# Second self-attention of a two-layer block: first half's projections and rotations moved into the last quarter of the cross-attention, softmax sums taken as extra value columns, and a new order of work

### Which function is being tuned?

```python
def _L1_attn_ref(x, Wq, Wk, Wv, Wo):            # x: 32 x 32 x 256, 16 heads of 16
    Q, K, V = (proj(Wq), proj(Wk), proj(Wv))
    Q = _apply_rope(Q, cos, sin)                # pairs (2i, 2i+1) rotated by position
    K = _apply_rope(K, cos, sin)
    scores = jnp.einsum('bhnd,bhmd->bhnm', Q, K) / jnp.sqrt(jnp.asarray(d_k, x.dtype))
    scores = jnp.where(causal, scores, -jnp.inf)
    attn = jax.nn.softmax(scores, axis=-1)
    out = jnp.einsum('bhnm,bhmd->bhnd', attn, V)
    out = out.transpose(0, 2, 1, 3).reshape(B, N, D)
    return jnp.einsum('oi,bni->bno', Wo, out)

...
x = x + _L1_xattn_ref(_layernorm(x), ctx_1024, ...)     # 8 heads of 64, 257 keys
x = x + _L1_attn_ref(_layernorm(x), Wq, Wk, Wv, Wo)
x = x + _L1_ffn_ref(_layernorm(x), ...)                 # 4 experts
```

### What does the change do?

- The key and query projections of stage e's first half run inside steps 29 and 30 of stage d, with their copies on ScalarE in steps 30 and 31; the rotation of those keys stands in VectorE's steps 31 and 32 of stage d, that of the queries and VectorE's share of the spreading between stage d's last step and its last residual addition. ScalarE's share of the spreading stands ahead of its copies of the last heads.
- The value rows get four more columns per group of heads, which mark the head. So the product with the unnormalised exponentials gives each head's sum beside its output. VectorE divides the output (128x256) by the sums instead of summing and dividing the probabilities (128x512).
- The value product is turned round: the transposed probabilities (32 columns) are the stationary operand and the 68 value columns move. Its output has rows on the partitions, so it is transposed once more (`turn_att`), and ScalarE copies that.
- The order of stage e is new: only four value projections stand ahead of the first scores; the first 16 keep-warm matmuls are gone, the second 16 stay ahead of the second half's scores; the first half's value products and output projections are spread over both halves.
- Tiles move in the arena, and the layer norm's second half uses banks 4 and 5.

The diff, cut to its core:

```diff
-        LN_BANKS = ((0, 1, 2, 3), (4, 5, 6, 7), (4, 5, 6, 7), (0, 1, 2, 3), (6, 7, 6, 7), (4, 5, 6, 7))
+        LN_BANKS = ((0, 1, 2, 3), (4, 5, 6, 7), (4, 5, 6, 7), (0, 1, 2, 3), (6, 7, 4, 5), (4, 5, 6, 7))
...
-        KX_AT, VX_AT = {1: (0, 8192), 4: (10256, 0)}, {1: (26000, 12288), 4: (18448, 4112)}
+        KX_AT, VX_AT = {1: (0, 8192), 4: (10256, 0)}, {1: (26000, 12288), 4: (30752, 4112)}
+        VW = {1: QH * HD, 4: QH * HD + QH}
...
-        VX_COPIED = {1: (4, 6), 4: (5, 6)}
+        VX_COPIED = {1: (4, 6), 4: (7, 8)}
+        e_att, e_inv = [small[:, 512 + D * s:512 + D * s + D] for s in range(2)], small[:, 256:256 + G * H]
...
+        def pe_project_in_e(pe, c, n, o):
+
+            j, m = 1 - c // 2, c % 2
+            for kk in range(DT):
+                i = pe.matmul(o, w_e(j)[:, kk, m * P:m * P + P], zT[:, kk, n * HALF:n * HALF + HALF],
+                              start=(kk == 0), stop=(kk == DT - 1))
+            i.then_inc(self_sems[4]["proj"], 1)
...
+            def values(g):
+
+                pe.wait_ge(q["turned"], g + 1)
+                if g % 4 == 0:
+                    pe.wait_ge(q["vx"], VX_COPIED[4][g // 4])
+                if g >= 2:
+                    pe.wait_ge(a_norm, G + g - 1)
+                for m in range(NQ):
+                    for b in range(BG):
+                        i = pe.matmul(bank[6 + g % 2][b * L:b * L + L, m * VW[4]:m * VW[4] + VW[4]],
+                                      pT[g % 2][:, m, b * L:b * L + L], Vx[g // 4][:, g % 4 * BG + b, m, :],
+                                      start=True, stop=True)
+                i.then_inc(q["av"], 1)
+
+            def turn_att(g):
+
+                pe.wait_ge(a_norm, G + g + 1)
+                pe.wait_ge(q["lowered"], 6 + 2 * (g % 4 // 2))
+                if g >= 4:
+                    pe.wait_ge(q["added"], g - 3)
+                for m in range(DT):
+                    i = pe.transpose(bank[g % 4][:, 256 + m * P:256 + m * P + P], e_att[g % 2][:, m * P:m * P + P], ident)
+                i.then_inc(a_attturn, 1)
+
+            def project(g):
+
+                pe.wait_ge(q["y"], g + 1)
+                for kk in range(DT):
+                    i = pe.matmul(bank[g % 4][:, 0:D], yT[:, kk, g * P:g * P + P], w_e(3)[:, kk, :], start=(kk == 0),
+                                  stop=(kk == DT - 1))
+                i.then_inc(q["out"], 1)
+
+            for g in range(4):
+                if g == 2:
+                    pe.wait_ge(d_x, G)
+                values_in(g)
+            scores(0)
+            scores(1)
+            pe.wait_ge(q["v_out"], 2)
+            pe_turn_z(pe, 4, 1)
+            scores(2)
+            scores(3)
+            pe_wait_zT(pe, 4, 1)
+            pe.wait_ge(q["v_out"], 4)
+            for c in range(4):
+                pe_project_in_e(pe, c, 1, bank[(6, 7, 4, 5)[c]][:, :])
+            pe.wait_ge(q["k_out"], 4)
+            for g in range(4, G):
+                if g == 6:
+                    pe.wait_ge(q["q_out"], 4)
+                values_in(g)
+            turn(0)
+            turn(1)
+            values(0)
+            turn(2)
+            values(1)
+            turn(3)
+            pe.wait_ge(q["lowered"], 4)
+            pe_keep_warm(pe, WARM_ROPE, 3)
+            for g in range(4, G):
+                scores(g)
+            values(2)
+            turn(4)
+            values(3)
+            turn_att(0)
+            turn(5)
+            turn_att(1)
+            project(0)
+            for g in range(4, G):
+                values(g)
+                turn_att(g - 2)
+                project(g - 3)
+                if g < 6:
+                    turn(g + 2)
+            for g in (6, 7):
+                turn_att(g)
+                project(g - 1)
+            project(7)
+
...
+        def act_keys_queries_e(act, c, n, o):
+
+            q = self_sems[4]
+            act.wait_ge(q["proj"], 4 * n + c + 1)
+            dst = (kT_of[4], qT_of[4])[c // 2]
+            act.activation(dst[:, c % 2, n * HALF:n * HALF + HALF], o, ACT.Copy).then_inc(q[("k_out", "q_out")[c // 2]], 1)
...
+                act.activation(S[:, g, :], S[:, g, :], ACT.Exp, scale=HD ** -0.5).then_inc(q["probs"], 1)
+
+            def turned(g):
+
+                act_turned(act, 4, g)
+
+            def att_out(g):
+
+                act.wait_ge(a_attturn, G + g + 1)
+                act.activation(yT_of[4][:, :, g * P:g * P + P],
+                               bank[g % 4][:, 256:512].rearrange("p (k t) -> p k t", k=DT), ACT.Copy).then_inc(q["y"], 1)
+
+            for g in range(4):
+                values_in(g)
+            act_zT(act, 4, 1)
             for g in range(4):
                 exps(g)
...
+            for c in range(4):
+                act_keys_queries_e(act, c, 1, bank[(6, 7, 4, 5)[c]][:, :])
+            for g in range(4, G):
+                values_in(g)
+            turned(0)
             act.wait_ge(q["rope"], 12)
             act_spread_keys(act, 4, 0, 1)
...
+            for g in range(1, 4):
+                turned(g)
+            exps(4)
+            exps(5)
+            turned(4)
+            exps(6)
+            att_out(0)
+            turned(5)
+            att_out(1)
+            exps(7)
+            for g in range(6, G):
+                att_out(g - 4)
+                turned(g)
+            for g in range(4, G):
+                att_out(g)
 
...
+            for half in range(2):
+                pool.tensor_copy(Vx_of[4][half][:, :, :, QH * HD:].rearrange("p b m h -> p (b m) h"),
+                                 const[:, None, C_BATCH:C_BATCH + QH].broadcast_to([P, B // 2 * NQ, QH])
+                                 ).then_inc(q["vx"], 1)
+            pool.wait_ge(q["vx"], 6)
...
+        def dve_rope_swap(dve, t, n):
+
+            for m in range(DT):
+                i = dve.stream_shuffle(rot[:, m, :], t[:, m, n * HALF:n * HALF + HALF], ROPE_SWAP)
+            link(dve, i)
+
+        def dve_rope_scale(dve, t, n):
+
+            cos, sin = (const[:, None, c:c + L].broadcast_to([P, B // 2, L]) for c in (C_COS, C_SIN))
+            for m in range(DT):
+                r = rot[:, m, :].rearrange("p (b j) -> p b j", j=L)
+                dve.tensor_tensor(r, r, sin, ALU.mult)
+                i = dve.tensor_tensor(halves(t, m, n), halves(t, m, n), cos, ALU.mult)
+            link(dve, i)
+
+        def dve_rope_add(dve, t, n):
+
+            q = self_sems[4]
+            for m in range(DT):
+                c = slice(n * HALF, n * HALF + HALF)
+                dve.tensor_tensor(t[:, m, c], t[:, m, c], rot[:, m, :], ALU.add).then_inc(q["rope"], 2)
+            dve.wait_ge(q["rope"], 8 * n + (4 if t is kT_of[4] else 8))
+
+        def dve_rope_queries(dve, n):
+
+            dve.wait_ge(self_sems[4]["q_out"], 2 * n + 2)
+            for part in (dve_rope_swap, dve_rope_scale, dve_rope_add):
+                part(dve, qT_of[4], n)
...
             def normalize(g):
 
...
+                dve.wait_ge(q["av"], g + 1)
+                if g >= 2:
+                    dve.wait_ge(a_attturn, G + g - 1)
+                av = bank[6 + g % 2][:, 0:NQ * VW[4]].rearrange("p (m c) -> p m c", m=NQ)
+                inv = e_inv[:, g * H:g * H + H].rearrange("p (m h) -> p m h", m=NQ)
+                link(dve, dve.reciprocal(inv, av[:, :, QH * HD:]))
+                dve.tensor_tensor(e_att[g % 2].rearrange("p (m h d) -> p m h d", m=NQ, h=QH),
+                                  av[:, :, 0:QH * HD].rearrange("p m (h d) -> p m h d", h=QH),
+                                  inv[:, :, :, None].broadcast_to([P, NQ, QH, HD]), ALU.mult).then_inc(a_norm, 1)
+
+            lower(0)
+            dve_zT(dve, 4, 1)
+            for g in range(1, 4):
                 lower(g)
...
+            dve.wait_ge(q["k_out"], 4)
+            for part in (dve_rope_swap, dve_rope_scale, dve_rope_add):
+                part(dve, kT_of[4], 1)
+            dve_rope_queries(dve, 1)
+            normalize(0)
+            normalize(1)
+            for g in range(4, G):
+                lower(g)
+            normalize(2)
+            normalize(3)
+            dve_residual(dve, 4, 0)
+            for g in range(4, G):
+                dve_residual(dve, 4, g - 3)
                 normalize(g)
...
+            for g in range(5, G):
                 dve_residual(dve, 4, g)
...
+                elif u == 5 and q == 3:
+                    wait_weights(pe, 4)
+                    pe_wait_zT(pe, 4, 0)
+                    for c in range(2):
+                        pe_project_in_e(pe, c, 0, bank[6 + c][:, :])
+                elif u == 6 and q == 3:
+                    pe.wait_ge(self_sems[4]["k_out"], 2)
+                    for c in range(2):
+                        pe_project_in_e(pe, 2 + c, 0, bank[6 + c][:, :])
                 elif u == 7 and q >= 1:
                     if q < 3:
                         pe.wait_ge(d_qk_act, 4 * (q + 2))
                     else:
-                        pe_wait_zT(pe, 4, 0)
```

(135 more changed lines are left out.)

### What did one profiled run look like?

The page is one execution under the profiler, slowest core; times in us unless marked ns, Lnnn a source line. Parts: engine busy times, 40 slices in busy tenths (PEclk is TensorE's granted clock), DMA queues, the critical chain, the costliest instruction groups (busy, mean ns, idle before and its releaser), DMA issues.

```text
span 916.9 us, 13956 instructions
## 1 busy us (share of the span) xinstructions
PE 816.4 (89%) x5470; PEld 663.0 (72%) x5470; DVE 608.4 (66%) x1100; ACT 388.0 (42%) x716; POOL 297.0 (32%) x242
## 2 busy tenths in 40 slices
PE   6989245889789999996899999989979999999998
PEld 4556134664578888885798989877657589898988
DVE  6454999759778888854465656646875293939391
ACT  3323524223267677651665555734323440404040
POOL 5000596003541121122565555652400522323210
PEclk9989667689999999998999999999997999999999
DMA  8940000058169999927143333200002201111001
GB/s 346 419 170 1 0 1 1 1 209 341 54 211 346 336 326 349 329 64 257 46 163 116 116 115 116 93 1 27 1 2 85 99 1 47 46 46 47 1 1 47
DMA packets 23587, 114.11 MB, mean 124 GB/s; under 512 B 2497, under 2 KB 9953, under 8 KB 11745
## 3 DMA queue, kind: packets, MB, share of 16 engines
q1 hardware_dynamic: 20450, 109.02, 31.4%
q0 software_dynamic: 3072, 4.20, 2.3%
HBM read 107.97 MB, written 5.24 MB: 123 GB/s over the span
## 4 chain that ended last, share of the span: by engine, by line
PE 71%; DVE 20%; ACT 3%; issue 3%; POOL 1%; DMA 1%; ACTq 0%; DVEq 0%; POOLq 0%
PE psum L135 36%; PE psum L1515 6%; DVE arena L947 4%; PE psum L1217 3%; PE psum L560 3%; DVE arena L946 2%; DVE f_hT_hi L2012 2%; PE psum L1551 2%; PE psum L631 2%; PE psum L1561 2%; PE psum L1879 2%; PE psum L276 2%; PE psum L1527 1%; PE psum L1202 1%; DVE arena L1344 1%
## 5 line engine op out<-in xcount | busy, mean ns | idle before, releaser
L1317 DVE TENSOR_TENSOR we_lo<-arena,we_hi 128x1024 fp32r<-128x1024 f32 x80 | 96.1, 1219 | 21.7 <-ACT we_hi L1268 21.7
L1973 ACT ACTIVATE arena<-psum,bcol 128x512 f32<-128x512 f32 x64 | 44.0, 689 | 114.4 <-PE psum L135 88.3
L1268 ACT ACTIVATE we_hi<-arena 128x1024 fp32r<-128x1024 f32 x80 | 80.8, 1056 | 0.0
L135 PE MATMUL psum<-f_w_lo,f_hT_hi 128*128 128x256 f32 x256 | 72.5, 283 | 0.0
L135 PE MATMUL psum<-f_w_hi,f_hT_hi 128*128 128x256 f32 x256 | 72.5, 283 | 0.0
L135 PE MATMUL psum<-f_w_hi,f_hT_lo 128*128 128x256 f32 x256 | 72.5, 283 | 0.0
L1864 POOL CAST f_w_hi<-arena 128x2048 fp32r<-128x2048 f32 x8 | 16.0, 1996 | 167.8 <-PE psum L135 60.1
L276 PE MATMUL psum<-const 128*128 128x256 f32 x160 | 44.6, 446 | 26.1 <-DVE arena L947 21.4
L1442 POOL DMA_INDIRECT acc_rows<-w_even,arena x16 | 25.6, 1598 | 127.9 <-DMA acc_rows<-w_even,arena 98.4
L1515 PE MATMUL psum<-arena 128*128 128x257 f32 x256 | 62.5, 387 | 1.0 <-DVE arena L1721 0.9
L276 PEld LDWEIGHTS psum<-const 128*128 128x128 f32 x160 | 36.1, 229 | 34.0 <-issue 18.2
(11 more groups left out here) (280 smaller groups left out, 2241.5 us busy)
## 6 DMA issues: line engine op xcount, KB each, us to landing
arena<-in_ctxT SPq DMA_DIRECT2D x16, 1028.0 KB, 9.0
arena<-in_ctx SPq DMA_DIRECT2D x16, 1024.0 KB
arena<-in_we_g SPq DMA_DIRECT2D x16, 1024.0 KB, 7.3
arena<-in_we_u SPq DMA_DIRECT2D x16, 1024.0 KB, 10.0
arena<-in_we_d SPq DMA_DIRECT2D x16, 1024.0 KB, 5.0
arena<-in_f_w SPq DMA_DIRECT2D x8, 1024.0 KB, 4.8
arena<-in_ctx_last SPq DMA_DIRECT2D x8, 512.0 KB
w_odd<-in_w SPq DMA_DIRECT2D x1, 2048.0 KB, 21.5
```

The costliest lines, as they stand in the source:

```text
L135: r = pe.matmul(o, lhsT[i][at_l], rhs[j][at_r], start=(start and n == 0), stop=(stop and n == 2))
L1268: act.activation(we_part(we_hi[e % 2], i), we_part(we[e % 3], i), ACT.Copy).then_inc(c_whi, 1)
L1317: dve.tensor_tensor(we_part(we_lo[e % 3], i), we_part(we[e % 3], i), we_part(we_hi[e % 2], i).bitcast(F32), ALU.subtract).then_inc(c_wlo, 1)
L1973: act.activation(f_tmp[c % 2], bank[c % 4][:, :], ACT.Gelu, bias=bcol[:, K_BE1 + e * 8 + m:K_BE1 + e * 8 + m + 1]).then_inc(f_gel, 1)
```

### How fast was the old version?

| | before |
|---|---|
| median of 3 executions | 918.68 us (918.37 to 919.04) |
| profiled execution: its time, its span | 918.67 us, 916.9 us |
| TensorE matmul busy | 816.4 us, 89% of the span |
| VectorE busy | 608.4 us, 66% |
| ScalarE busy | 388.0 us, 42% |
| GpSimd busy | 297.0 us, 32% |
| TensorE busy in 571 to 604 us (last quarter of stage d) | 32.23 of 33.00 us, granted clock 1.00 |
| TensorE busy in 668 to 690 us (second half of stage e) | 15.71 of 22.00 us, granted clock 0.85 |
| TensorE busy in 690 to 707.5 us (end of stage e) | 15.32 of 17.50 us, granted clock 0.80 |

### What was predicted before the run?

The prediction took stage e to be bound by engines taking turns before the first scores, and its tail by waits on VectorE's division. Sum: 918.7 - 8.6 (first scores) - 3 (tail) = 907.1 us; forecast 907, range 902 to 913.

### Faster or slower?

The kernel now needs 1.2% less time.

The changed kernel takes 906.69 us (median of 4 executions, 905.73 to 912.78) against 918.86 us: ratio 0.9876, 95% interval 0.9827 to 0.9924. The profiled execution took 905.78 us with a span of 903.8 us, 13.1 less than before.

A forecast was written before the change was run, and what follows sets the result against it.

The forecast's parts named there:

- The first scores: Start of stage e: first scores at 637.1 us instead of 645.7, only four value projections ahead, a gain of 8.6 us.
- The stall at stage d's end: Keys' rotation on VectorE ahead of the last low part: stage d's end slips 4.2 us more.
- The projections only move: End of stage d: TensorE is already busy there, so the projections' 7.03 us make stage d end that much later.
- The second half keeps the gain: Second half of stage e: keeps its 7.07 us of keep-warm matmuls and should keep the 8.6 us gain.
- The tail: Keep-warm matmuls' end to next layer norm's transposes: 27.5 us becomes 24 to 25 with VectorE's division off the loop, 3 less.
- The strongest way to the other side: TensorE idles some 5 us at stage d's end, its clock stays low through the tail: 921 us; slower given 0.04.

### Why was the prediction right in time and incomplete in its causes?

All times below are taken over the stretch from the layer norm's transposes in step 28 of stage d to those ahead of stage f: 110.4 us before, 96.9 with the change (95.2 in another execution of it). The tail is its last part, from the second half's first scores on.

The main cause of the shorter time, as far as the runs undo it, is the new place of the layer norm's second half: in the kernel before, the first half's rotation started behind its transposes and copies. With the first half's projections and rotations put back behind stage d, putting these transposes and copies back as well made the first scores 5.2 us later and the stretch 7.3 us longer. The other large part is the tail, 5.6 us shorter with VectorE's division taken out from between exponential and transpose.

- **The time.** 907 us was forecast, 906.69 us measured; that they are so close is luck. The terms of the sum were off and partly made up for each other: 8.6 us were forecast for the first scores and 6.9 us came (8.5 in the other execution); nothing was forecast for the way from there to the second half's first scores and 1.0 us came; 3 us were forecast for the tail and 5.6 us came. That is 11.6 us forecast, 13.5 us in the stretch and 12.2 us between the medians. The executions of the changed kernel spread from 905.73 to 912.78 us.
- **The first scores: the changed kernel's chain right, its clock left out.** The prediction added up when stage d would end and put four value projections behind it. The chain was this one. What it lacked was TensorE's lower clock behind the wait at stage d's end: the last value product took 2.9 us at a granted clock of 0.50, 1.7 us before at 1.00, and the last head outputs 5.3 us at 0.71 instead of 3.7. These 2.8 us, less 1.1 by which the other terms were smaller, are the missing 1.7 us. In the other execution the head outputs ran at 1.00.
- **The first scores: why they were late before was read incompletely.** The prediction put it down to projection, copy, rotations and spreading following each other, and the gain to moving the projections and rotations into stage d, with half of the value projections left out ahead of the scores. With that move undone, the 16 keep-warm matmuls ahead of the scores put back and the rest of the new order kept, the first scores came only 1.6 us later than in the profiled execution of the change (3.2 us later than in the other), and still 5.3 us earlier than before. Before, the layer norm's transposes stood behind all 7.0 us of projections in TensorE's queue, and ScalarE's copy of the keys and VectorE's rotation stood behind the copies of those transposes. The rotation started 9.1 us after the first projection, though the keys' half of the projections takes only the first 3.5 us. With only this order put back on top of the undone move, the rotation started 9.1 us after the projections again, the first scores came 53.2 us into the stretch (before 53.3), though only four value projections stood ahead of them, and the stretch grew from 98.3 to 105.6 us. The trace before showed it. VectorE copied the layer norm (L202) and waited for ScalarE's copies of the keys (L809), which stood behind ScalarE's own copy of the layer norm:

```profile
629.75 0.60 ACT L249 ACTIVATE zT<-psum 128x512 f32<-128x512 f32 x1 [4.77 <-PE psum L264]
630.19 0.69 DVE L202 COPY zT<-psum 128x512 f32<-128x512 f32 x1 [3.58 <-PE psum L264]
630.25 2.06 ACT L809 ACTIVATE arena<-psum 128x512 f32<-128x512 f32 x4
631.37 0.01 DVE L977 LOAD_MASK_SELECT z<-arena  x1 [0.49 <-ACT arena L809]
```

- **The stall at stage d's end: right.** 4.2 us were forecast for the scale and add steps of the keys' rotation, which now stand on VectorE ahead of the last low part (the subtraction whose result stage d's last value product needs). TensorE waited 5.2 us there with the change and 1.4 before, so 3.8 us came. With the two steps put behind the low part it waited 1.4 us again, 2.1 us came back at the next wait, and the first scores came 2.9 us earlier (1.3 by the other execution). This is what the overlap pays: it hides the rotation and stretches stage d. The wait before:

```profile
611.38 0.39 PE L135 MATMUL psum<-d_pT_hi,d_n_hi 128*128 128x256 f32 x1 [1.41 <-DVE d_pT_lo L1741]
```

- **The projections only move: right.** They took twice 3.60 us in stage d, 7.03 us behind it. From step 28's transposes to stage d's last transposes the kernel took 24.3 instead of 17.7 us.
- **The second half keeps the gain: right.** From the first scores to the second half's the kernel took 28.2 us, 29.2 before.
- **The tail: cause right, size off.** VectorE's division between exponential and transpose was said to hold it, for 3 us. The tail is 5.6 us shorter. In the kernel before, TensorE's transposes of the probabilities waited 1.9 and 3.1 us for that division (L1004):

```profile
680.95 0.66 PE L617 MATMUL psum<-const,arena 128*128 128x128 f32 x4 [1.87 <-DVE arena L1004]
684.67 1.12 PE L617 MATMUL psum<-const,arena 128*128 128x128 f32 x4 [3.07 <-DVE arena L1004]
```

With the old division put back into the changed kernel ahead of the second half's transposes, and the later division kept, the tail took 29.4 us instead of 22.2; as that run divides twice, it shows that the division's place holds the tail but does not size the removal. The forecast's sum had no term for TensorE's clock here either: the tail before had a mean of 0.76 for 19.4 us of busy time, the changed one 1.00 for 19.8 us with more matmuls; with the division back it was 0.88. So the waits cost twice, as idle time and as slower matmuls.

- **The strongest way to the other side** was a lower clock from stage d's end through to the tail, for 921 us. The lower clock came behind that wait, but it lasted only through the value product and the head outputs; the first half and the tail ran at 1.00.

The parts, put back one after the other:

| us | first scores | whole stretch |
|---|---|---|
| before | 53.3 | 110.4 |
| the change, projections and rotations behind stage d, layer norm's copies ahead of the rotation | 53.2 | 105.6 |
| the change, projections and rotations behind stage d | 48.0 | 98.3 |
| the change (in another execution) | 46.4 (44.8) | 96.9 (95.2) |

So 1.5 us of the stretch are the overlap with stage d (3.1 by the other execution), 7.3 the layer norm's place and 4.8 the rest, which is the shorter tail less a slower first half in the run of the second row. Of the 7.3 us, 5.2 came at the first scores and 2.1 behind them, with matmuls slowed after a wait that the kernel before did not have. The split holds for this sequence: the overlap with the layer norm's copies left at their old place was not run. The value columns, the turned value product and the mixing of both halves were not undone one by one either.

### What carries over to other kernels?

Before moving work to another stage, look at what its start waits for in each engine's own queue: here a copy that nobody needed yet stood ahead of the copy and rotation that the chain ran through. Reordering it brought 5.2 us at the first scores, the overlap on top of it 1.6 (3.2 by another execution). Work that is put ahead of the last steps of a saturated stage on another engine may hold those steps; read which wait ends last there. Taking an operation out of a loop between two engines can be worth more than the idle time it ends: here TensorE's mean clock over the tail rose from 0.76 to 1.00 with the change, and fell to 0.88 with the division put back.

### What did the runs show of the hardware?

- The same program, after the same wait of 5.2 us on TensorE and twelve matmuls that took 2.9 us in both, ran the next 32 matmuls in 5.32 us in one execution and in 3.73 us in another. The stretch of 6 us had a mean granted clock of 0.71 and of 1.00. The two runs with the old division put back, which are the same up to there, took 5.59 and 5.30 us. A single trace doesn't price such a drop.
- VectorE's 128x512 products of the rotation took 0.88 us instead of 0.69 us while GpSimd copied value rows; the first one beside the copies still took 0.69. From the run with the projections put back behind stage d:

```profile
637.66 0.69 DVE L1156 TENSOR_TENSOR z<-z,const 128x512 f32<-128x512 f32 x1
638.27 0.88 DVE L1157 TENSOR_TENSOR arena<-arena,const 128x512 f32<-128x512 f32 x1
```

```profile
637.68 9.70 POOL L1027 COPY arena<-arena 32x256 f32<-32x256 f32 x16 [22.00 <-ACT arena L962]
```

The Trainium skill (SBUF — State Buffer, Who interferes with whom) says that a VectorE instruction with two SBUF inputs contends with a GpSimd instruction that reads SBUF. The trace agrees, with 0.2 us on each of the products behind the first.
